# Turning the normalised tokens in 32 by 32 blocks on VectorE instead of whole on TensorE, in a gated cross-attention and expert block

**Trace summary.** One profiled execution on the slowest core, in us unless ns is written; L12 is line 12 of the kernel. 1 busy time (PEld: TensorE's weight loads), 2 busy tenths in 40 slices (PEclk: granted clock), 3 DMA queues, 4 the chain that ended last, 5 costly groups with the idle time before them and its releaser, 6 DMA issues.

```text
span 464.1 us, 9339 instructions
## 1 busy us (share of the span) xinstructions
PE 422.6 (91%) x2917; PEld 280.8 (61%) x2917; DVE 303.1 (65%) x681; ACT 225.0 (48%) x774; POOL 176.4 (38%) x200
## 2 busy tenths in 40 slices
PE   2688998999989987989699999999999999999997
PEld 2455666666756753434355665556555488888885
DVE  3489989988999745990355555545555887856513
ACT  2869998899799813200144344434443633112211
POOL 3655767576757610002322332233300277730000
PEclk9989999999999999999799999999999999999999
DMA  6413475332221105928415544455442377840202
GB/s 187 142 58 87 151 244 162 94 110 73 69 75 40 48 24 203 448 97 363 157 59 169 184 159 145 154 181 171 146 118 92 115 234 243 284 122 0 90 0 90
DMA packets 27549, 64.84 MB, mean 140 GB/s; under 512 B 5104, under 2 KB 7152, under 8 KB 27248
## 3 DMA queue, kind: packets, MB, share of 16 engines
q1 hardware_dynamic: 21744, 45.40, 27.9%
q0 software_dynamic: 5760, 18.88, 13.5%
HBM read 45.39 MB, written 18.87 MB: 138 GB/s over the span
## 4 chain that ended last, share of the span: by engine, by line
PE 72%; DVE 13%; ACT 8%; issue 4%; DMA 1%; POOL 0%; DVEq 0%; ACTq 0%
PE bank L645 19%; PE bank L607 15%; PE bank L404 9%; PE bank L621 7%; ACT experts L704 6%; PE bank L445 5%; PE bank L462 3%; PE bank L513 3%; PE bank L497 2%; PE bank L450 2%; DVE experts L861 2%; PE bank L504 2%; DVE experts L874 1%; DVE oT_parts L879 1%; PE bank L596 1%
## 5 line engine op out<-in xcount | busy, mean ns | idle before, releaser
L704 ACT ACTIVATE experts<-bank,experts 128x128 f32<-128x128 f32 x256 | 91.7, 415 | 3.2 <-DVE experts L861 3.2
L383 POOL DMA_INDIRECT gathered<-xn_dram,slot_token x40 | 38.6, 964 | 127.5 <-PE bank L404 89.3
L345 POOL TENSOR_TENSOR experts<-experts 128x512 f32<-128x512 f32 x64 | 66.3, 1046 | 39.4 <-DVE experts L868 39.4
L404 PE MATMUL bank<-ident,experts 128*128 128x128 f32 x384 | 60.9, 291 | 19.1 <-DVE experts L856 9.6
L607 PE MATMUL bank<-experts,shared 128*64 x320 | 75.0, 388 | 0.0
L610 PE MATMUL bank<-xnT,shared 128*64 128x256 f32 x320 | 74.9, 388 | 0.0
L404 PEld LDWEIGHTS bank<-ident,experts 128*128 128x128 f32 x384 | 45.5, 147 | 40.4 <-DVE experts L856 12.9
L704 ACT ACTIVATION_READ_ACCUMULATOR experts<-bank,experts 128x1 f32 x256 | 65.5, 256 | 0.0
L645 PE MATMUL bank<-x_parts,ws_parts 128*128 128x512 f32 x264 | 61.7, 391 | 0.0
L607 PEld LDWEIGHTS bank<-experts,shared 128*64 128x64 f32 x320 | 42.9, 139 | 24.7 <-issue 4.7
L645 PEld LDWEIGHTS bank<-x_parts,ws_parts 128*128 128x128 f32 x264 | 49.6, 188 | 10.7 <-issue 0.5
(11 more groups left out here) (138 smaller groups left out, 727.0 us busy)
## 6 DMA issues: line engine op xcount, KB each, us to landing
y_dram<-shared SPq DMA_DIRECT2D x40, 256.0 KB, 2.3
xs<-x SPq DMA_DIRECT2D x16, 256.0 KB, 3.2
experts<-keys_t SPq DMA_DIRECT2D x64, 64.0 KB, 1.9
xn_dram<-experts SPq DMA_DIRECT2D x16, 256.0 KB, 3.3
experts<-w_t SPq DMA_DIRECT2D x1, 4096.0 KB, 14.0
out<-xs SPq DMA_DIRECT2D x16, 256.0 KB, 2.9
ws_down<-wc_t SPq DMA_DIRECT2D x1, 1024.0 KB, 7.4
experts<-ctx SPq DMA_DIRECT2D x4, 256.0 KB, 3.8
```

The lines of the kernel that those rows point to most:

```text
L345: pool.tensor_tensor(p4, p4, s4, ALU.mult).then_inc(normed[j], 1)
L383: pool.indirect_dma_start(gathered[:, t % RING, :], None, xn_dram, bass.IndirectOffsetOnAxis(ap=slot_token[:, t:t + 1].bitcast(U32), axis= ...
L404: last = pe.transpose(dst[:, c * P:(c + 1) * P], src[:, c * P:(c + 1) * P], ident[:, :])
L704: last = nc.scalar.activation(probs[:, h * P:(h + 1) * P], bank[j][:, g * P:(g + 1) * P], ACT.Exp, bias=neg_max[:, h:h + 1], accum_out=row ...
```

**Starting point.**

| | before |
|---|---|
| median of 3 executions | 464.51 us (464.3 to 466.12) |
| profiled execution, its own time | 466.16 us |
| its span | 464.1 us |
| busy over the span: PE, DVE, ACT, POOL | 91%, 65%, 48%, 38% |
| busy from 100 to 120 us: PE, DVE, ACT, POOL | 17.75, 18.04, 17.82, 12.70 us of 20 |

**Reference program.**

```python
def _layernorm(x): ...                       # over 512 features, eps 1e-5
# attention: x is 16 x 128 x 512, ctx_512 is 16 x 128 x 128
q = _layernorm(x)
qh = q.reshape(b, s, 4, 4, 32).transpose(0, 2, 3, 1, 4)     # b, group, head, token, d
kh = vh = ctx_512.reshape(b, s, 4, 32).transpose(0, 2, 1, 3)
probs = softmax(einsum('bghsd,bgtd->bghst', qh, kh) / sqrt(32))
out = einsum('bghst,bgtd->bghsd', probs, vh)
x = x + tanh(g_xattn) * (out.transpose(0, 3, 1, 2, 4).reshape(b, s, 512) @ Wc.T + bc)
# then: x = x + tanh(g_ffn) * (two of 16 experts + shared expert)(_layernorm(x))
```

**Modification.** The normalised tokens are turned by VectorE's transpose, which turns each 32 x 32 block in its place, straight from `xn` to `qT`. A strip of 32 partitions of `qT` then holds a group of 32 tokens (with all 16 heads side by side) instead of one head of each group, so bank j of the scores holds tokens 32j to 32j+31 of all heads, with the head inside the group and the token on the partitions. The order of the columns of the attention output is put right where VectorE reads it from PSUM to split it. TensorE's four transposes of the tokens and ScalarE's copy of them go; the fourth copy of the turned probabilities goes from VectorE to ScalarE, behind the third.

```diff
-            def x_transpose(b, i):
-                need(pe, xn1, b + 1)
-                turn_free(i, (pT_saved[2], 4, 1), (pT_saved[0], 4, 1), (logits_saved, 8, QUAD), (qT_saved, 3, 1))
-                four_transposes(turn[0], xn[:, b % 2, :]).then_inc(xT_done, 1)
...
             def p_transpose(b, j, i):
                 need(pe, normed[j], b + 1)
                 if j == 0:
-                    turn_free(i, (logits_saved, 8, QUAD), (qT_saved, 3, 1), (pT_saved[2], 5, 1))
+                    turn_free(i, (logits_saved, 8, QUAD), (pT_saved[2], 5, 1))
...
                     p_transpose(i - 4, 2, i)
                     p_transpose(i - 4, 3, i)
-                if has(i, 2):
-                    x_transpose(i - 2, i)
...
-            def save_qT(b):
-                need(act, xT_done, b + 1)
-                need(act, scored, HG * (b - 1))
-                nc.scalar.activation(qT[:, b % 2, :], turn[0][:, :], ACT.Copy).then_inc(qT_saved, 1)
...
                     save_pT(i - 3, 0)
                     save_pT(i - 3, 1)
                     save_pT(i - 3, 2)
+                    save_pT(i - 3, 3)
...
-                if has(i, 1):
-                    save_qT(i - 1)
...
             def norm_x(b):
                 u = b % 2
                 need(dve, rs1, b + 1)
-                need(dve, xT_done, b - 1)
+                need(dve, qT_saved, b - 1)
...
+            def turn_x(b):
+                u = b % 2
+                need(dve, xn1, b + 1)
+                need(dve, scored, HG * (b - 1))
+                nc.vector.transpose(qT[:, u, :], xn[:, u, :]).then_inc(qT_saved, 1)
...
-            def save_pT(b, j):
-                need(dve, pT_done[j], b + 1)
-                need(dve, pv_done, b)
-                nc.vector.tensor_copy(probsT[:, j, :], turn[j % 2][:, :]).then_inc(pT_saved[j], 1)
...
-                nc.vector.tensor_copy(oT_parts[:, b % 2, 0, :], out_bank[:, :]).then_inc(oT_high, 1)
+                nc.vector.tensor_copy(oT_parts[:, b % 2, 0, :].rearrange("p (j a s) -> p a j s", j=HG, a=HG),
+                                      out_bank[:, :].rearrange("p (a j s) -> p a j s", a=HG, j=HG)).then_inc(oT_high, 1)
...
-                nc.vector.tensor_tensor(oT_parts[:, u, 1, :], out_bank[:, :],
-                                        oT_parts[:, u, 0, :].bitcast(F32), ALU.subtract).then_inc(oT_low, 1)
+                nc.vector.tensor_tensor(oT_parts[:, u, 1, :].rearrange("p (j a s) -> p a j s", j=HG, a=HG),
+                                        out_bank[:, :].rearrange("p (a j s) -> p a j s", a=HG, j=HG),
+                                        oT_parts[:, u, 0, :].rearrange("p (j a s) -> p a j s", j=HG, a=HG).bitcast(F32),
+                                        ALU.subtract).then_inc(oT_low, 1)
...
                 if has(i, 1):
                     norm_x(i - 1)
-                if has(i, 3):
-                    save_pT(i - 3, 3)
+                    turn_x(i - 1)
```

More of the change, by code:

```diff
@@ L202, in flamingo_block @@
         keys_loaded = [sem(f"keys_loaded{n}") for n in range(2)]
-        xT_done, qT_saved = sem("xT_done"), sem("qT_saved")
+        qT_saved = sem("qT_saved")
         scored = sem("scored")
@@ L483, in router @@
                     pe.wait_ge(gates_loaded, 16 * 2)
-                turn_free(i, (qT_saved, 2, 1), (pT_saved[2], 4, 1), (pT_saved[0], 4, 1), (logits_saved, 8, QUAD))
+                turn_free(i, (pT_saved[2], 4, 1), (pT_saved[0], 4, 1), (logits_saved, 8, QUAD))
                 for c in range(DC):
```

**Estimate beforehand.** The attention stage was taken as bound by a wait chain round VectorE, TensorE and ScalarE, about 9.2 us a block. Terms +0.7 - 1 - 1.5 - 0.5, about -2.3 us, took 464.5 to 462.2 us, range 459.5 to 467.

**After the run.** The edit hardly moved the run time (+0.48%).

The changed kernel took 467.8 us (median of 14 executions, 465.1 to 469.91) beside 464.78 us of the kernel before (14 executions, 462.93 to 466.87): ratio 1.0048, 95% interval 1.0029 to 1.0068, so by the ratio 2.2 us slower (1.3 to 3.2 us); the two medians themselves lie 3.0 us apart.

A forecast was written before the change was run, and what follows sets the result against it.

The forecast's parts named there:

- the copy of 0.68 us is replaced by a turning of 0.6 to 0.7 us, plus about 0.1 us of waiting: VectorE, steady attention blocks: turning replaces the fourth probabilities' copy and waits for the normalisation; about +0.1 us per two-block loop.
- a microsecond on the chain costs half a microsecond a block, +0.7 us over the stage: Steady attention blocks: the VectorE, TensorE, ScalarE chain takes 18.41 us per two blocks, so additions are half paid; +0.7 us.
- the ramp gives back 1.5 us: First blocks: one turning of about 0.7 us replaces transposes and their copy; 1 us for the first, perhaps 0.5 us next.
- the router steps give back 1 us: Three places where the router runs: four TensorE transposes, 0.66 us on the chain, go; about 1 us back in all.
- the last blocks lose the VectorE copy, 0.5 us: Last attention blocks, with no tokens left to turn: the VectorE copy of probabilities goes, a gain of 0.5 us.
- ScalarE's exchange of copies is even: ScalarE: one copy of 0.5 to 0.6 us goes and one like it comes, earlier; no net change.
- The strongest way to be slower: Attention blocks: turning four-byte values at half pace, 1.3 us, grows the loop by 0.7 us; about 468.5 us in all.

**Why the prediction was wrong.**

The prediction was 462.2 us, 0.5% faster; the kernel became 0.48% slower (467.8 us beside 464.78 us, interval of the ratio 1.0029 to 1.0068), outside the range. It had added up a loss of 0.7 us and gains of 3 us. The loss came out twice as large, and of the gains hardly any came.

**The main cause of the loss.** VectorE's turning stands right behind the normalisation whose result it reads, and ahead of the second maximum (the maximum over the scores of the second of four banks, for which ScalarE's second set of exponentials waits). An operation that does not read the one before it starts some 0.07 us ahead of that one's end; the turning starts 0.03 us after it. The turning itself is 0.03 us longer than the copy that left, and the normalisation 0.04 us. Together the second maximum starts 3.78 us after the adding of the attention output, where it was 3.63 us, and the second set of exponentials waits for it. A block takes 9.40 us instead of 9.31 us, and the 13 intervals from the second to the 15th block take 122.64 us instead of 121.23 us. With nothing changed but the turning put behind the second maximum, the same intervals took 121.16 us and the kernel 1.0013 (0.9988 to 1.0037) of the time before, against 1.0048. With a second turning at the old place, which starts the second maximum 0.59 us later, a steady block took 10.00 us and the kernel 1.0182 of the time before. What the place costs is shown by these two kernels; how the 0.15 us divide into the wait for the operand and the longer operations is read from the traces.

**Why no gain made up for it.** The kernel with the turning moved has all that was to bring a gain and not the loss, and it was not faster than the kernel before: its interval leaves 0.6 us at most of the 3 us. What was taken off TensorE was not what the blocks waited for, at the router steps hardly either (two groups of four blocks with one such step each took 37.49 and 37.34 us before and 37.25 us each with the turning moved), and the work taken off the first blocks met a load.

**Step: the copy of 0.68 us is replaced by a turning of 0.6 to 0.7 us, plus about 0.1 us of waiting.** Right in kind and nearly in size: the turning took 0.711 us, the wait for the operand cost 0.1 us, and the stretch up to the second maximum grew by 0.15 us. No row of the trace of before stood behind the 0.1 us.

**Step: a microsecond on the chain costs half a microsecond a block, +0.7 us over the stage.** Too small by half. The rate was worked out for the loop through VectorE, TensorE and ScalarE, which takes two blocks to close. But there was a second loop, VectorE and ScalarE alone, that closes in one block. In the block before the change that ends with the adding at 115.86 us, ScalarE began its second set of exponentials 0.74 us after the start of the second maximum; after, where it waits for that maximum (0.47 us between two exponentials that otherwise follow at 0.34 to 0.35 us), the same distance was 0.71 us. So this loop had 0.03 us to spare, and what was added beyond that is paid in full: 0.15 - 0.03 = 0.12 us worked out, 0.09 to 0.11 us measured in a block. With the second turning 0.59 us more gave 0.59 us more in a steady block. The 13 intervals cost +1.4 us, and that with whatever the router steps gave back. The chain of waits of the kernel before did not show this loop, since it prints only the wait that ended last.

**Step: the ramp gives back 1.5 us.** This is the largest miss in the traces. The first scores did come earlier: ScalarE ended two sets of exponentials at 13.08 us, where it did so at about 14.4 us before. But the load of the output weights, `wc_t`, hidden until then, became what ScalarE waits for, 2.39 us, until 15.47 us, and the first adding came at 32.40 us against 32.10 us. The landing of that load lay between 13.2 and 15.5 us in five traces of changed kernels, and the ramp with it: where it landed at 13.2 us (the kernel with the turning moved), the first adding came at 31.18 us, 0.9 us earlier than before. So part of the forecast gain is there in some executions; in the traced one it was not. Holding the keys of the third block and the loads behind them back until `wc_t` had landed (15.01 us) made the kernel no faster, 1.0047 of the time before. Why the landing varies is open.

**Step: the router steps give back 1 us** (where the router's products run, once in four blocks, the four transposes of the tokens were on the chain). Little of it came. Four blocks with one router step took 37.49 us before (50.56 to 88.05 us) and 37.72 us after (50.98 to 88.70 us), the next four 37.34 and 37.75 us, where four plain ones are about 37.2 and 37.6 us. So the router's extra time fell from about 0.3 to 0.1 us in the first group and stayed at 0.1 us in the second.

**Step: the last blocks lose the VectorE copy, 0.5 us.** Nothing came, and no row stood behind the number: the last interval was 11.08 us before and 11.06 us after, and the one ahead of it grew from 9.04 to 9.30 us. It is 9.30 us with the turning moved too, so the turning's place is not the reason for this 0.26 us.

**Step: ScalarE's exchange of copies is even.** It holds in the steady blocks. The fourth copy now runs ahead of the exponentials, and TensorE waits up to 0.8 us for it ahead of the product with the values; yet with that copy in the same place and only the turning moved, the blocks were as fast as before the change.

**The strongest way to be slower**, a turning at half pace, did not occur (0.711 us for 128 x 512 values of four bytes). The result was slower by another way.

Put together at the last adding of the traces: +0.3 us at the first block, +0.06 us at the second, +1.41 us in the 13 intervals behind it, nothing at the last, which is 1.75 us; the timed runs say 2.2 us with an interval of 1.3 to 3.2 us. The rest of 0.5 us is within the interval and was not traced to a cause. Beside the forecast, -2.3 us, that is 1.7 us missed in the steady blocks and the router steps together (+1.4 us for +0.7 - 1), 1.9 us in the ramp of the traced execution and 0.5 us at the end.

**What to carry to other kernels.**

Ask of every operation that is put into an engine's fixed order not only how long it is but whether it reads what the one ahead of it writes, and what another engine awaits behind it; here 0.15 us more ahead of what ScalarE awaits cost about 1% of each block (9.40 us for 9.31 us), and the same turning behind that operation cost nothing (9.28 us). Before a rate such as "half of it is paid" is used, look for a shorter loop between two engines: compare how long after its input a consumer starts with how long it would take at least, and treat a slack of some hundredths of a microsecond as none. And work that is taken off a ramp brings only what the next load leaves: with the load landing at 15.5 us the first adding came 0.3 us later than before, with 13.2 us 0.9 us earlier. Before several small gains are added up, ask for each whether the stage waits for the engine that is relieved: 3 us were forecast here, and the kernel that had them all and not the loss was within 0.4% of the time before.

**What the runs showed of the hardware.**

On VectorE a 128 x 512 operation that waits for the one just ahead started 0.03 us behind its end (110.67 against 110.64 us), and one that does not wait for it about 0.07 us ahead of its end (108.45 against 108.52 us); the wait costs about 0.1 us. The statistics that read what the adding has just written show the same 0.03 us in the trace of before (107.32 against 107.29 us). The page "VectorE: DVE Perf Modes" of the Trainium skill, section "The DRAIN you can't avoid", says of a chain of eight copies that a semaphore after each costs nothing extra, and elsewhere in the section that a next operation that is not held starts earlier. The traces here agree with the second; the first does not carry over to a turning that waits for the normalisation just ahead of it, and for this kernel the measured 0.1 us decides.

The 32 by 32 turning of 128 x 512 values of four bytes took 0.711 us, and start to start 0.63 us, as fast as a copy from PSUM of that size to within 0.03 us. Reading PSUM in runs of 32 values instead of straight through cost nothing (0.659 us, 0.69 us before).
